# A graph network on one core: TensorE gets filler products at the end of each round and in the node stages of the edge-gated layers

## The chip, the cores and the metric

The kernel runs on one core of one Trainium2 chip. The metric is the time of one execution on the device, in microseconds (us). TensorE multiplies matrices, VectorE (DVE) and ScalarE (ACT) work elementwise, GpSimd (POOL) clears and builds index data, SyncE (SP) issues most DMAs.

## The reference

Four graph layers run over one graph of 3125 nodes with 64 features and 53125 edges. Each starts with a layer norm and a ReLU and ends with `x = x + layer(h)`.

```python
# 1. relational layer, twice: gather, weigh, sum by target, GRU
t = einsum('nd,rde->rne', output, weight)
swh = segment_sum(t[rel_type, src] * norm, dst); hstate = gru(swh, hstate)
# 2. signed GCN, twice   3. spline conv, twice: gathered rows times edge weights, summed by target
# 4. edge-gated layer, five times
h = leaky(x @ W1[l] + b1[l]) @ W2[l] + b2[l]
e = leaky(edge_attr @ We1[l] + be1[l]) @ We2[l] + be2[l]
agg = segment_sum(h[src] * e * dot_scale[l], dst)
out = x + agg * res_w[l]
x = (out - mean) * rsqrt(var + eps) * ln_g[l] + ln_b[l]
```

## The kernel before, in words

The program is a series of blocks. In each block every engine has its own list of instructions and waits on semaphores of the others; between blocks all engines meet at a barrier (`rejoin`). Two kinds of block alternate.

A **round** goes over the edges once: six rounds are written by `weighted_pass` (two relational, two signed, two spline), five by `edge_gated_pass`. With this data each runs once per layer. A round takes 25 chunks of edges. TensorE gathers node rows with one-hot products (line 801, bf16, the table split in three bf16 parts), DVE weighs the messages, and TensorE sums them by target with products against a widened one-hot tile `dsthot` (line 815, in the edge-gated rounds line 2042). The edge-gated rounds also compute the gate: hidden products at lines 2005 and 2007, gate products at line 2018. At a round's end TensorE has done its last sum, while DVE still adds the last chunk's sums to `acc` (line 820) and works out the next window (`next_windows`, lines 718 to 732); then comes the barrier.

A **node stage** lies between two rounds and turns sums into the next table. The one that matters here is `edge_gated_nodes(post, l)`. It is built three times: before the first edge-gated round (`post` false), in a loop for l = 1 to 4, and after the last round (`l` None). Its parts on TensorE, in order:

- line 1775 (only with `post`): 25 fp32 products that turn the sums round; their weights are `node_cols(acc01, b)`, every 25th column of `acc`. DVE adds them to `y` in four quarters (1816) and computes the layer norm in two halves (336 to 348, 1821, 1824; ACT does a part at 364).
- Then, unless `l` is None, a pipeline over seven chunks of four 125-node tiles (the last has one tile): transposes of `y` (1198), ACT copies them to `h_t` (1205), first product (1751, 500 columns), ACT adds the bias (1806), DVE applies the leaky ReLU (1861), second product (1760), DVE adds a bias (1866) and splits the rows in three bf16 parts (1877 and 1879). TensorE starts the pipeline when the first half of `y` is ready (`y_ready`, set by line 1824).

TensorE's order in the pipeline is written out:

```python
turn_y(0)
for c in range(len(C4)):
    if c + 1 < len(C4):
        turn_y(c + 1)
    first_product(c)
    if c >= 1:
        second_product(c - 1)
second_product(len(C4) - 1)
```

In the trace an fp32 product stands as two records, an fp32 transpose or a bf16 product as one.

Of the kernel before, what the change touches and what calls it, by code (L numbers as in the profile page):

```python
# [6 lines left out]
BF16 = mybir.dt.bfloat16  # L7
# [37 lines left out]
def gnn_kernel(nc, a, out):  # L45
    ctx = ExitStack()
    with ctx:
        def sb(name, shape, dt=F32):
            return ctx.enter_context(nc.sbuf_tensor(name, shape, dt))
# [59 lines left out]
        ident2 = sb("ident2", [128, D])  # L109
        degsel = sb("degsel", [128, 3])  # L110
        epsc = sb("epsc", [128, 1])
        iota_i = sb("iota_i", [128, WIN], I32)
        iota0 = sb("iota0", [128, WIN])
        attr_row = sb("attr_row", [TP, CH], I32)
# [153 lines left out]
        with nc.Block() as block:  # L268
            @block.gpsimd
            def _(pool):  # L270
                nc.gpsimd.memset(eg_all[:], 0.0).then_inc(cleared, 1)
                nc.gpsimd.memset(ident[:], 0.0).then_inc(pool_done, 1)
                nc.gpsimd.iota(iota_i[:], pattern=[[1, WIN]], base=0, channel_multiplier=0).then_inc(pool_done, 1)
                nc.gpsimd.iota(code_i[:], pattern=[[SL, REL]], base=1, channel_multiplier=1).then_inc(pool_done, 1)
                nc.gpsimd.iota(addr[:], pattern=[[SL * AG, CH], [0, CT]], base=0,
                               channel_multiplier=0).then_inc(pool_done, 1)
                nc.gpsimd.iota(attr_row[:], pattern=[[TP, CH]], base=0, channel_multiplier=1).then_inc(pool_done, 1)
                pool.wait_ge(pool_done, 1)
                nc.gpsimd.affine_select(out=ident[:], in_=ident[:], compare_op=ALU.not_equal, fill=1.0,
                                        base=0, pattern=[[-1, 128]], channel_multiplier=1).then_inc(pool_done, 1)  # L280
                pool.wait_ge(pool_done, 6)

            @block.vector
            def _(v):
                for t in (y_all, b_rz, w1pn, off, turn_no, spl_root):
                    nc.vector.memset(t[:], 0.0).then_inc(dve_done, 1)
                nc.vector.memset(ones_row[:], 1.0).then_inc(dve_done, 1)
                nc.vector.memset(epsc[:], LN_EPS).then_inc(dve_done, 1)
                v.wait_ge(pool_done, 6)
                nc.vector.tensor_copy(iota0[:], iota_i[:]).then_inc(dve_done, 1)  # L290
                nc.vector.tensor_copy(code_p[:], code_i[:]).then_inc(dve_done, 1)
                nc.vector.tensor_tensor(ident2[:], ident[:, 0:D], ident[:, D:2 * D], op=ALU.add).then_inc(dve_done, 1)
                nc.vector.tensor_reduce(degsel[:], ident[:].rearrange("p (q k) -> p k q", q=4)[:, 0:3, :],
                                        AX, ALU.add).then_inc(dve_done, 1)
                v.wait_ge(dve_done, 12)

            @block.sync
            def _(sp):
                n = 0
                for k, name in enumerate(("src", "dst", "edge_type_3")):  # L300
                    sp.dma_start(raw_i[:, k, :], a[name].rearrange("(c i) -> c i", c=CH)).then_inc(loads, 16)
                for k, v in ((3, a["edge_weight"]), (2, a["edge_weight1"].rearrange("e o -> (e o)"))):
                    sp.dma_start(raw_f[k], v.rearrange("(c p t) -> c p t", c=CH, t=CT)).then_inc(loads, 16)
                sp.wait_ge(loads, 16 * 5)

            @block.scalar
            def _(act):
                act.dma_start(x[:], a["x"].rearrange("(p b) c -> p b c", b=TB)).then_inc(loads2, 16)
                act.dma_start(wrel[:], a["L0_gnn_weight"].rearrange("r d e -> d r e")).then_inc(loads2, 16)
                act.wait_ge(cleared, 1)  # L310
                act.dma_start(gru_nat[:, 0], a["L0_gnn_w_ih"].rearrange("(g d) e -> d g e", g=3)).then_inc(loads2, 16)
                act.dma_start(gru_nat[:, 1], a["L0_gnn_w_hh"].rearrange("(g d) e -> d g e", g=3)).then_inc(loads2, 16)
                bi, bh = a["L0_gnn_b_ih"].unsqueeze(0), a["L0_gnn_b_hh"].unsqueeze(0)
                act.wait_ge(dve_done, 2)
                act.dma_start(b_rz[D:D + 1, :], bi[:, 0:2 * D]).then_inc(loads2, 16)
                act.dma_start(w_hh[D:D + 1].rearrange("p g e -> p (g e)"), bh).then_inc(loads2, 16)
                act.dma_start(b_in[:], bcast_rows(a["L0_gnn_b_ih"][2 * D:3 * D], TP)).then_inc(loads2, 16)
                act.dma_start(gb[:, 0:1], a["L0_gnn_gamma"].unsqueeze(1)).then_inc(loads2, 16)
                act.dma_start(gb[:, 1:2], a["L0_gnn_beta"].unsqueeze(1)).then_inc(loads2, 16)
                n = 9  # L320
                for k, s in enumerate("pn"):
                    act.dma_start(w1_nat[:, k], a[f"L1_gnn_W1{s}"]).then_inc(loads2, 16)
                    act.dma_start(w2_nat[:, k], a[f"L1_gnn_W2{s}"]).then_inc(loads2, 16)
                    act.dma_start(b1pn[:, k], bcast_rows(a[f"L1_gnn_b1{s}"], TP)).then_inc(loads2, 16)
                    act.dma_start(b2pn[:, k], bcast_rows(a[f"L1_gnn_b2{s}"], TP)).then_inc(loads2, 16)
                    n += 4
                act.wait_ge(loads2, 16 * n)
# [385 lines left out]
            rejoin()  # L713


        def next_windows(v):

            nc.vector.tensor_scalar(turn_no[:, 1:2], turn_no[:, 0:1], 1.0, None, ALU.add).then_inc(windows_set, 1)
            v.wait_ge(windows_set, 1)
            nc.vector.tensor_scalar(off[:, 2:3], turn_no[:, 1:2], lev_w[:], float(WIN), ALU.is_ge, ALU.mult)  # L720
            nc.vector.scalar_tensor_tensor(turn_no[:, 0:1], turn_no[:, 1:2], lev_w[:], turn_no[:, 1:2],
                                           ALU.is_lt, ALU.mult).then_inc(windows_set, 1)
            v.wait_ge(windows_set, 2)
            nc.vector.tensor_tensor(off[:, 1:2], off[:, 0:1], off[:, 2:3], op=ALU.add).then_inc(windows_set, 1)
            v.wait_ge(windows_set, 3)

            nc.vector.scalar_tensor_tensor(off[:, 0:1], off[:, 1:2], span_w[:], off[:, 1:2],
                                           ALU.is_lt, ALU.mult).then_inc(windows_set, 1)
            v.wait_ge(windows_set, 4)
            nc.vector.tensor_scalar(win_f[:], first_row[:], off[0:1, 0:1], float(N), ALU.add, ALU.min).then_inc(windows_set, 1)  # L730
            v.wait_ge(windows_set, 5)
            nc.vector.tensor_copy(win_row[:], win_f[:]).then_inc(windows_set, 1)
            v.wait_ge(windows_set, 6)
# [103 lines left out]
        def sweep(eng, turn):  # L837

            turn((None, 0), 0)
            with eng.Fori(0, (CH - 3) // 2) as i:  # L840
                turn((i, 1), 1)
                turn((i, 2), 0)
            turn((None, CH - 2), 1)
            turn((None, CH - 1), 0)
# [37 lines left out]
        def weighted_pass(lev, stage, attr_part, dst_from, hot_from, turn_attr):  # L882
# [20 lines left out]
            with nc.Block(no_gpsimd_drain=True) as block:  # L903
# [173 lines left out]
                def _(pe):  # L1077
# [53 lines left out]
                    hots_here((None, 0), 0)  # L1131
                    gather((None, 0), 0)
                    sweep(pe, turn)

                @block.scalar
                def _(act):
# [599 lines left out]
        def edge_gated_nodes(post, l):  # L1736


            with nc.Block() as block:
                @block.tensor  # L1740
                def _(pe):
# [28 lines left out]
                    if post:  # L1770
                        for c, (b0, b1) in enumerate(QUARTERS):
                            if c >= 2:
                                pe.wait_ge(y_added, c - 1)
                            for b in range(b0, b1):
                                m = nc.tensor.matmul(ps[0:TP, c % 2, (b - b0) * D:(b - b0 + 1) * D],  # L1775
                                                     node_cols(acc01, b), ident2[:], start=True, stop=True)
                            m.then_inc(sums_turned, 1)
                    if l is not None:
                        turn_y(0)
                        for c in range(len(C4)):  # L1780
# [6 lines that stand above are left out]
# [127 lines left out]
        def edge_gated_pass(lev):  # L1914
# [11 lines left out]
            with nc.Block(no_gpsimd_drain=True) as block:  # L1926
# [70 lines left out]
                def _(pe):  # L1997
# [60 lines left out]
                    hidden((None, 0), 0)  # L2058
                    sweep(pe, turn)
                    scatter((None, CH - 1), 1)  # L2060

                @block.vector
                def _(v):
# [99 lines left out]
```

## Time and profile before

| | |
|---|---|
| median of 3 runs | 3938.93 us (3933.96 to 3944.36) |
| the profiled execution's own time | 3943.07 us |
| its span, first to last instruction | 3941.4 us |
| TensorE busy (matmul) | 3504.6 us, 89% |
| TensorE busy (weight load) | 3064.5 us, 78% |
| VectorE busy | 2594.9 us, 66% |
| ScalarE busy | 1449.5 us, 37% |
| granted TensorE clock, mean | 0.891 of 2.4 GHz |

PEclk in the views below is the share of full speed that was granted to TensorE: 1.00 is 2.4 GHz, 0.50 is 1.2 GHz. A matmul's busy time runs to its modelled end, so a row's time is a little longer than the distance to the next row's start.

### The profile page before, as it was taken

What the parts mean: (1) busy time and instruction counts of PE and PEld (TensorE: products, weight loads), DVE (VectorE), ACT (ScalarE), POOL (GpSimd) and SP (SyncE); (2) the same over time, 40 slices, a digit from 0 to 9 for tenths busy, and PEclk for the clock granted to TensorE, in tenths of its full rate; (3) what the DMA queues carried; (4) which work ended last, traced back from release to release, by engine and by line L of the source; (5) the groups of instructions that cost most, each with busy time, mean ns of one, the idle gap of its engine ahead of it and who ended that gap; (6) DMA issues with size and microseconds to landing.
All of it is one profiled execution on the core that took longest, in us unless ns stands there. A gap on an engine that the chain in (4) does not pass through costs nothing. (4 is left out here: it accounts for less than half of the span.)

```text
span 3941.4 us, 130149 instructions
## 1 busy us (share of the span) xinstructions
PE 3504.6 (89%) x53732; PEld 3064.5 (78%) x53732; DVE 2594.9 (66%) x4650; ACT 1449.5 (37%) x1751; POOL 742.3 (19%) x502
## 2 busy tenths in 40 slices
PE   6657998799689989979989889979988998998997
PEld 5646998699679989968878768858867876886886
DVE  5647884465445554467657668858877876886886
ACT  1003221333233243344434235525534543553553
POOL 1754750372057047000000000000000000000000
PEclk9877997799589999979979879969988996996998
DMA  1234551465078656538736426616644662662664
GB/s 56 117 27 124 169 155 47 128 194 166 1 233 267 226 162 187 179 122 298 274 99 208 158 97 213 214 61 217 210 136 145 217 210 74 207 215 82 206 217 151
DMA packets 266779, 637.25 MB, mean 162 GB/s; under 512 B 60495, under 2 KB 96651, under 8 KB 266411
## 3 DMA queue, kind: packets, MB, share of 16 engines
q1 hardware_dynamic: 224200, 554.52, 42.6%
q10 hardware_dynamic: 23232, 66.49, 4.5%
q0 software_dynamic: 19200, 14.12, 1.9%
q8 instruction: 111, 1.82, 0.2%
q14 instruction: 36, 0.29, 0.0%
HBM read 557.52 MB, written 81.46 MB: 162 GB/s over the span
## 5 line engine op out<-in xcount | busy, mean ns | idle before, releaser
L792 ACT CAST dsthot<-hot 128x816 f32<-128x816 bf16 (+3 forms) x550 | 672.5, 1223 | 773.2 <-PE ps L2042 417.2
L801 PEld LDWEIGHTS ps<-parts,codes 125*128 125x128 bf16 x15000 | 624.1, 99 | 213.7 <-issue 150.5
L815 PE MATMUL ps<-dsthot,msg 128*64 128x136 f32 (+1 forms) x7500 | 701.7, 285 | 10.6 <-ACT dsthot L792 3.7
L801 PE MATMUL ps<-parts,codes 125*128 125x64 bf16 (+1 forms) x15000 | 693.6, 205 | 16.1 <-SPq L946 16.1
L815 PEld LDWEIGHTS ps<-dsthot,msg 128*64 128x64 f32 (+1 forms) x7500 | 598.8, 155 | 40.6 <-ACT dsthot L792 19.4
L996 DVE TENSOR_TENSOR msg<-ps,pay_on 128x768 f32<-128x768 f32 (+1 forms) x400 | 396.6, 991 | 304.5 <-PE ps L801 284.3
L875 POOL DMA_INDIRECT attr_slots<-attr_in,addr x425 | 539.7, 1270 | 154.1 <-issue 128.3
L801 PE MATMUL ps<-parts,hot 125*128 125x64 bf16 (+1 forms) x13125 | 473.9, 198 | 42.3 <-DVE hot L771 32.3
L801 PEld LDWEIGHTS ps<-parts,hot 125*128 125x128 bf16 x13125 | 454.0, 99 | 66.0 <-DVE hot L771 33.4
L2018 PEld LDWEIGHTS ps<-acc,parts 64*128 64x128 f32 x6250 | 391.3, 191 | 65.3 <-issue 65.3
L2018 PE MATMUL ps<-acc,parts 64*128 64x64 f32 x6250 | 425.9, 280 | 12.9 <-DVE parts L2067 12.6
L2042 PE MATMUL ps<-dsthot,msg 128*64 128x136 f32 x6250 | 431.9, 284 | 2.7 <-DVE msg L2105 2.7
L2067 DVE SCALAR_TENSOR_TENSOR parts<-parts 128x896 f32<-128x896 f32 x250 | 256.4, 1025 | 248.0 <-ACT parts L1980 248.0
L2042 PEld LDWEIGHTS ps<-dsthot,msg 128*64 128x64 f32 x6250 | 368.4, 137 | 16.4 <-issue 3.8
L2085 DVE TENSOR_TENSOR msg<-ps,acc 128x448 f32<-128x448 f32 x500 | 263.9, 569 | 34.2 <-PE ps L2018 22.6
L2005 PE MATMUL ps<-parts,acc 64*128 64x512 f32 x500 | 252.2, 585 | 35.6 <-issue 25.8
L2105 DVE TENSOR_TENSOR msg<-ps,msg 128x448 f32<-128x448 f32 x500 | 263.9, 569 | 8.6
L2095 DVE TENSOR_TENSOR msg<-msg,pay_on 128x448 f32<-128x448 f32 x500 | 263.5, 569 | 0.2
L1896 POOL MEMSET acc<- 128x3261 f32 x5 | 14.1, 2817 | 1323.9 <-PE ps L1775 1322.5
L1978 ACT ACTIVATE parts<-ps,acc 128x512 f32<-128x512 f32 x250 | 158.6, 634 | 284.9 <-PE ps L2007 284.9
L792 ACT CAST dsthot<-wide 128x1768 f32<-128x1768 bf16 (+2 forms) x104 | 130.4, 1256 | 317.3 <-PE ps L815 164.2
L2007 PE MATMUL ps<-parts,acc 64*128 64x384 f32 x500 | 230.1, 541 | 0.0
(290 smaller groups left out, 3530.0 us busy)
## 6 DMA issues: line engine op xcount, KB each, us to landing
hot<-dst_hots SPq DMA_DIRECT2D x202, 442.0 KB, 4.9
codes<-src_hots SPq DMA_DIRECT2D x202, 416.0 KB, 3.3
hot<-dst_hots SPq DMA_DIRECT2D x202, 408.0 KB, 5.9
codes<-src_hots SPq DMA_DIRECT2D x202, 384.0 KB, 3.7
parts<-attr_turned SPq DMA_DIRECT2D x127, 448.0 KB, 3.8
codes<-rel_rows SPq DMA_DIRECT2D x50, 800.0 KB
pay<-pay_dram SPq DMA_DIRECT2D x277, 87.5 KB, 4.2
codes<-src_rows SPq DMA_DIRECT2D x25, 800.0 KB
```

The costliest lines, as they stand in the source:

```text
L792: return nc.scalar.copy(dsthot[:, s, 0:b1 - b0, :], dst16[q][:, b0 * WIN:b1 * WIN].rearrange("p (n w) -> p n w", w=WIN))
L801: m = nc.tensor.matmul(where(b - b0), hot_tile(r, b), table[:, b, k, r * width:(r + 1) * width], start=(r == 0 and k == 0), stop=(r == mas ...
L815: m = nc.tensor.matmul(o, lhs(b - b0), dsthot[:, s, b - b0, :], start=begin, stop=end)
L875: nc.gpsimd.indirect_dma_start(out=attr_slots[:, :], out_offset=bass.IndirectOffsetOnAxis(ap=addr[:, c, t:t + 1], axis=0), in_=attr_in[:, ...
L996: nc.vector.tensor_tensor(message(k, 2 * D).rearrange("p n (k c) -> p n k c", k=2), g.rearrange("p n (k c) -> p n k c", k=2), w.unsqueeze( ...
L2005: nc.tensor.matmul(ps[:, HA, 0:n * SL], eg[0:D, C_WE1:C_WE1 + 2 * D], attr_t[0:D, q, g0 * SL:(g0 + n) * SL], start=True, stop=True)
L2018: m = nc.tensor.matmul(ps[:, EA + t % 2, (t // 2) * D:(t // 2 + 1) * D], hid_e[r:r + D, k, hid_at(k, t // 4, (t % 4) // 2), :], eg[r:r + D ...
L2042: m = nc.tensor.matmul(ps[r:r + D, SA + q, 0:WIN], msg[:, k, (t % 2) * 7 * D + (t // 2) * D:(t % 2) * 7 * D + (t // 2 + 1) * D], dsthot[:, ...
L2067: nc.vector.scalar_tensor_tensor(t, t, 0.1, t, ALU.mult, ALU.max).then_inc(hid_ready, 1)
L2085: m = nc.vector.tensor_tensor(ms[j], rows(EA, j), eg[:, C_BE2:C_BE2 + D].unsqueeze(1).to_broadcast([128, ns[j], D]), op=ALU.add)
L2095: m = nc.vector.tensor_tensor(ms[j], ms[j], row_bc(pay_on[:, q, 2, b0 + j:b1:2], D), op=ALU.mult)
L2105: m = nc.vector.tensor_tensor(ms[j], rows(GA, j), ms[j], op=ALU.mult)
```

## The change

A new tile `filler` of 128 x 512 bf16 is set to ones at the start (one more memset, so a wait counts to 13). `keep_busy(bank, count)` issues `count` products of that tile with itself (128 rows, 128 weight columns, 512 columns) into one PSUM bank, which nothing reads. Ten of them, and a wait for their end, follow the last sum of every round (both `weighted_pass` and `edge_gated_pass`). Twenty, without a wait, stand in `edge_gated_nodes` behind the 25 products of line 1775, where `post` is true and `l` is not None, that is in four node stages.

```diff
+        filler = sb("filler", [128, 512], BF16)
...
+                nc.vector.memset(filler[:], 1.0).then_inc(dve_done, 1)
...
-                v.wait_ge(dve_done, 12)
+                v.wait_ge(dve_done, 13)
...
+        def keep_busy(bank, count):
+
+            for _ in range(count):
+                m = nc.tensor.matmul(ps[:, bank, :], filler[:, 0:128], filler[:, :], start=True, stop=True)
+            return m
...
@@ -1131,6 +1139,8 @@
                     gather((None, 0), 0)
                     sweep(pe, turn)
+                    keep_busy(0, 10).then_inc(pe_step, 1)
+                    pe.wait_ge(pe_step, 1)
...
@@ -1775,6 +1785,8 @@
                             m.then_inc(sums_turned, 1)
+                        if l is not None:
+                            keep_busy(4, 20)
                     if l is not None:
                         turn_y(0)
...
@@ -2058,6 +2070,8 @@
                     sweep(pe, turn)
                     scatter((None, CH - 1), 1)
+                    keep_busy(0, 10).then_inc(pe_step, 1)
+                    pe.wait_ge(pe_step, 1)
```

TensorE's program from the end of an edge-gated round into the node stage of the loop (each row: line, operation, names, form and count). Before:

```order
L2042 MATMUL ps<-dsthot,msg 64x136 x25
L1926 UNCONDITIONAL_BRANCH
L2126 REGISTER_ALU
L2126 COMPARE_AND_BRANCH
L2125 REGISTER_ALU
L2125 COMPARE_AND_BRANCH
L1740 UNCONDITIONAL_BRANCH
L1775 MATMUL ps<-ident,acc 125x64 x25
L1198 MATMUL ps<-ident,y 64x125 x8
L1751 MATMUL ps<-h_t,acc 128x500
```

The same place in the changed kernel, whose lines are numbered 8 to 12 higher here:

```order
L2054 MATMUL ps<-dsthot,msg 64x136 x25
L721 MATMUL ps<-filler 128x512 x10
L1938 UNCONDITIONAL_BRANCH
L2140 REGISTER_ALU
L2140 COMPARE_AND_BRANCH
L2139 REGISTER_ALU
L2139 COMPARE_AND_BRANCH
L1750 UNCONDITIONAL_BRANCH
L1785 MATMUL ps<-ident,acc 125x64 x25
L721 MATMUL ps<-filler 128x512 x20
L1208 MATMUL ps<-ident,y 64x125 x8
L1761 MATMUL ps<-h_t,acc 128x500
```

Nothing moved; ten filler products stand ahead of the barrier, and twenty between the turned sums and the transposes of `y`.

## Rows read from the trace of the kernel before

A row by stretch has the stretch (us from the span's start), its length, then busy time and number of instructions of PE, PEld, DVE, ACT and POOL (Rows 6: PEld alone, Rows 7 and 8: PE alone), the granted clock, the DMA share and GB/s. A row of the timeline has its start, the time it covers, engine, line, operation, names, form and count, and in brackets the idle time before it and what ended that.

**Rows 1.** The profile's page, head of the first two parts

```profile
span 3941.4 us, 130149 instructions
...
PEclk9877997799589999979979879969988996996998
```

**Rows 2.** Busy time by stretch (last looped node stage, next round's start), with clock

```profile
3592.30:3598.50 6.20, 0.00 (x0) 0.00 (x0) 5.75 (x26) 4.37 (x14) 2.82 (x1) 0.50 0.00 0
3598.50:3628.70 30.20, 29.95 (x89) 17.86 (x89) 19.25 (x48) 8.70 (x16) 0.00 (x0) 0.50 0.00 0
3633.60:3644.60 11.00, 8.49 (x71) 5.93 (x72) 3.10 (x5) 4.50 (x6) 0.00 (x0) 0.50 0.06 9
```

**Rows 3.** Timeline of TensorE: that node stage, and one restart after another

```profile
3305.83 1.19 PE L2005 MATMUL ps<-parts,acc 64*128 64x512 f32 x1 [8.74 <-issue]
...
3580.33 11.92 PE L1775 MATMUL ps<-ident,acc 128*125 128x64 f32 x50 [4.40 <-PEq L236]
3598.55 1.88 PE L1198 MATMUL ps<-ident,y 125*64 125x125 f32 x8 [6.30 <-DVE y L1824]
...
3603.29 2.03 PE L1751 MATMUL ps<-h_t,acc 64*128 64x500 f32 x2
3605.25 1.94 PE L1760 MATMUL ps<-acc,hid_t 128*125 128x64 f32 x8
...
3607.95 2.03 PE L1751 MATMUL ps<-h_t,acc 64*128 64x500 f32 x2
```

**Rows 4.** Timeline of VectorE in the pipeline of the same stage

```profile
3600.93 1.02 DVE L1824 TENSOR_TENSOR y<-h,acc 125x832 f32<-125x832 f32 x1
...
3606.07 0.68 DVE L1861 SCALAR_TENSOR_TENSOR hid_t<-hid_t 128x500 f32<-128x500 f32 x1 [2.19 <-ACT hid_t L1806]
3607.23 0.43 DVE L1866 TENSOR_TENSOR h<-ps,acc 125x256 f32<-125x256 f32 x1 [0.48 <-PE ps L1760]
...
3609.26 0.29 DVE L1877 CAST parts<-wide 125x256 bf16<-125x256 f32 x1
...
3630.22 0.22 DVE L1866 TENSOR_TENSOR h<-ps,acc 125x64 f32<-125x64 f32 x1
...
3631.45 0.20 DVE L1877 CAST parts<-wide 125x64 bf16<-125x64 f32 x1
```

**Rows 5.** Timeline at the round's end: TensorE's last sums, VectorE's last instruction

```profile
3574.32 1.61 PE L2042 MATMUL ps<-dsthot,msg 128*64 128x136 f32 x24 [0.54 <-DVE msg L2105]
...
3578.18 0.17 DVE L732 CAST win_row<-win_f 1x25 int32<-1x25 f32 x1
```

**Rows 6.** Weight loads of line 1775 either side of a fall of the clock

```profile
2582.40:2583.00 0.60, 0.60 (x3) 1.00 0.00 0
2583.00:2583.60 0.60, 0.60 (x4) 0.52 0.00 0
```

**Rows 7.** TensorE by stretch around two rises (line 801; transposes of line 1619)

```profile
1101.50:1105.00 3.50, 3.47 (x33) 0.50 1.04 306
1105.00:1108.40 3.40, 0.54 (x9) 0.99 1.02 283
...
1671.70:1678.50 6.80, 5.30 (x21) 0.50 0.18 71
1678.50:1681.90 3.40, 1.42 (x6) 1.00 0.00 0
```

**Rows 8.** TensorE by stretch in the signed node stage, around a fall

```profile
1388.30:1395.20 6.90, 5.60 (x40) 1.00 0.10 41
1395.20:1398.60 3.40, 1.68 (x12) 1.00 0.00 0
1398.60:1402.00 3.40, 1.13 (x5) 0.50 0.00 0
```

**Rows 9.** Timeline of TensorE there: like products at full clock

```profile
1389.10 1.04 PE L1529 MATMUL ps<-w2pn,hid_t 128*125 128x128 f32 x8
...
1391.09 0.65 PE L1519 MATMUL ps<-ident,wide 125*128 125x125 f32 x4 [0.38 <-DVE wide L1591]
```

## The prediction, made before the changed kernel was run

> **What bounds the kernel now.** I read the page first. Its line of granted clocks [rows 1] shows the rounds near full speed and dips between them, so I took the stretches between rounds with their clock, then the timeline of one node stage, engine by engine, and last the places where the clock rises or falls. A change that adds only idle products can gain nothing but clock, so two questions decide: where is TensorE slow and waited for, and does a filler reach that place.
>
> The place is the pipeline of the looped node stage. Before it TensorE stands idle for 6.30 us until DVE has the first half of `y` [rows 3]; then for 30.2 us TensorE is busy 29.95 us at granted clock 0.50, 1.2 GHz, while DVE is busy 19.25 us and ACT 8.70 us [rows 2]. TensorE bounds it: from one first product to the next it takes 4.66 us (3603.29 to 3607.95) [rows 3]. There are four such stages, with the same 6.3 us and 30 us each, and the twenty fillers stand exactly in that idle slot.
>
> **The twenty fillers: cost.** They start at 3592.2, when the 11.92 us of line 1775 end, and the transposes are wanted at 3598.55 [rows 3]: a slot of 6.3 us. At 1.2 GHz 33 bf16 products of 128 columns took 3.47 us [rows 7], so one of 512 columns takes 4 x 0.105 = 0.42 us; at 2.4 GHz half, 0.21 us. All twenty slow: 8.4 us. But they are dense, and after dense work the clock rose: line 801, which began at 1101.53, was at 1.00 from 1105.0, 3.5 us later, and line 1619 after 5.3 us of work [rows 7]. I take 4.5 us: 10.7 fillers slow, 9.3 fast (2.0 us), 6.5 us together, 0.2 us over the slot. With 3.5 us they take 6.0 us and fit; with 5.3 us, 6.9 us, 0.6 us over.
>
> **The twenty fillers: gain.** The pipeline then begins at 2.4 GHz. What is late next is DVE. For a chunk it does the leaky ReLU (0.68 us), then the bias and the split, from 3607.23 to 3609.55, 2.32 us; with 0.05 us between, 3.05 us [rows 4]. TensorE at full clock needs, for a chunk, four transposes 0.65 us and eight second products at most 1.04 us (the like ones of the signed stage, which have twice our columns [rows 9]), and for the first product half of 2.03 us [rows 3]: 2.7 us. So DVE sets the pace.
>
> I lay it out from the first transpose, T. DVE is free for the first leaky ReLU when line 1824 ends at 3601.95 [rows 4], T + 3.4; by then the first product is out and biased. TensorE's chain to the second one and its bias put DVE's second leaky ReLU at T + 4.7 to 5.4, and the first chunk's split ends at T + 7.8. Four more steps of 3.05 us end at T + 20.0; the sixth chunk with the short leaky ReLU adds 2.7 us, the last one-tile chunk 1.43 us (3630.22 to 3631.65) [rows 4]. DVE ends at T + 24.1. Now it ends at 3631.65, T + 33.1. That is 9.0 us saved, and the barrier and the next round come by as much earlier, since nothing else in the stage runs so long. Less the 0.2 us: 8.8 us a stage, **35 us** over four.
>
> **Does the clock hold?** This is the step I am least sure of. In the signed node stage TensorE, busy 5.60 of 6.90 us with products of the same sort, kept 1.00; then, busy 1.68 of 3.40 us, it was taken to 0.50 [rows 8]. In the pipeline it would be busy 2.7 us of 3.05, but the first product uses only 64 of 128 rows, and the last chunks leave it waiting for DVE. By my layout TensorE runs ahead in the first ten microseconds, with no gap over 0.5 us; the thin part comes after about T + 12, and there a slow clock costs little, because a second product at 1.94 us still ends before DVE asks for it, one chunk later. So I take the whole gain as the likeliest.
>
> **A rule on transposes.** The rise at 1678.5 came with nothing on TensorE but the transposes of line 1619 since 1673.2 [rows 7], so here transposes did count as work. The Trainium skill (TensorE: Matmul & The Clock Gate, Part 4) says that the full clock does not engage for transpose-mode products, since they do not count as busy in the same way. By the row the four transposes of a chunk help to hold the clock; by the rule they don't, which would be rival B. The row is of this kernel, so I go by it.
>
> **The ten fillers.** They add 2.1 us of TensorE behind the last sums, which end at 3575.9, so until 3578.1; DVE ends at 3578.35 [rows 5] and the barrier waits for it. Cost nothing, with a cover of 0.3 us; were it gone by as much, eleven rounds would pay 3 us. The gain is small too. After the edge-gated rounds comes line 1775, and it does not care: three of its weight loads began in 0.6 us at 1.00, and four in the next 0.6 us at 0.52 [rows 6]. Its weights are strided columns, and their loading seems to set its pace. The same kind of load opens the other node stages. Only the stages with wider products behind it (the second GRU stage, the first signed one) could keep some speed for a few microseconds, 0 to 3 us each; I take 1 us in all. The start of a round stays as it is: there TensorE ran 11.0 us at 0.50 [rows 2], and no filler stands before it. The memset at the start is one small instruction beside waits for loads.
>
> **The sum.** 35 + 1 = 36 us. From the profiled execution's own 3943.07 us (span 3941.4 [rows 1]) that is 3907; this execution lay 4.1 us above the median of the runs, so on the median 3903 us.
>
> **The rivals.**
>
> B, the clock falls early in the pipeline. It speaks for it that in all of the pipeline before, TensorE was busy without pause and was not raised [rows 2], and that the fall in [rows 8] came with TensorE half busy. Each microsecond at full clock then gives back (4.66 - 3.05)/4.66 = 0.35 us; held for 4 to 8 us that is 1.4 to 2.8 us, less 0.2 us of overrun: 1 to 3 us a stage, 5 to 11 us in all, centre 3931.
>
> C, the slower side: the clock does not rise in the fillers. They then take 8.4 us in a slot of 6.3 us, and the transposes, and behind them the whole TensorE-bound pipeline, start 2.1 us later, four times: +8.5 us, 3947. It decides against the change once the rise comes so late that the overrun is more than what is given back; at a rise after 5.3 us the overrun is only 0.6 us. Both dense stretches of [rows 7] rose by then, hence a small chance.
>
> D, the longer TensorE program disturbs its fetching of instructions. At one restart behind the loop's jump TensorE came 8.74 us after its last product, put down to issue, against 4.40 us before line 1775 [rows 3]; DVE's longer tail in that stage (3.0 against 2.4 us) explains 0.6 of the 4.3 us. One more such 3.7 us at each of eleven rounds' ends would be +41 us; with the gain of A it comes out near 3944, without it at 3980. The new instructions lie in a straight line behind the old ones, so I hold it for unlikely.
>
> **How the numbers follow.** A measurement of this kernel can tell about 0.3%, 12 us, from no change. A, as summed: 0.60, and its own range is 3896 to 3912 (7 to 9.5 us a stage, 0 to 6 us at the round ends). B 0.27, C 0.08, D 0.05. Faster by over 0.3%, under 3927: all of A and a B that holds long, 0.64. Within: most of B, and C, 0.30. Slower: D and a C with the round ends uncovered, 0.06. The range runs from A's low end, 3893, to 3934, where most of B is in; it leaves out C, D and the tails, 0.2.
>
> **What would show it.** In the profile after: granted clock 1.00 from within the fillers; the stretch from first transpose to DVE's last split 24 us long instead of 33; the first products 3.05 us apart, the longest wait there DVE's no more but TensorE's on DVE; line 1775 still 11.9 us long; DVE's last instruction of a round still the last before the barrier, and the round's start still slow. I am wrong if the clock is back at 0.50 within a few microseconds of the first transpose, or if the transposes start over a microsecond later than DVE's line 1824.

## The result, and the profile after

The changed kernel takes 3895.26 us (median of 4 runs, 3890.13 to 3902.59), against 3938.27 us before (median of 4): a ratio of 0.989 with a 95% interval of 0.987 to 0.992. A second measurement (after_again, below) gave 0.991 (0.989 to 0.993). The forecast was 3903 us. The profiled execution took 3890.13 us, with a span of 3888.4 us; its granted clocks stand against [rows 1].

```profile
span 3888.4 us, 130526 instructions
...
PEclk9987997699789999979979969979998998997998
```

The last looped node stage again, by stretch, with the columns of [rows 2]: the fillers at half and at full clock, the pipeline while the clock is up, its rest, and the start of the round behind it.

```profile
3545.30:3548.70 3.40, 3.34 (x8) 1.21 (x8) 3.19 (x20) 2.15 (x8) 2.72 (x1) 0.50 0.00 0
3548.70:3551.40 2.70, 2.58 (x12) 0.98 (x10) 2.46 (x7) 2.12 (x7) 0.00 (x0) 1.00 0.00 0
3551.40:3565.80 14.40, 13.46 (x70) 7.71 (x70) 13.09 (x32) 7.93 (x15) 0.00 (x0) 1.00 0.00 1
3565.80:3574.90 9.10, 5.20 (x20) 4.42 (x20) 8.30 (x26) 0.55 (x2) 0.00 (x0) 0.50 0.00 0
3580.40:3591.40 11.00, 9.93 (x95) 8.69 (x97) 5.28 (x9) 3.80 (x4) 0.00 (x0) 0.50 0.15 43
```

Where [rows 2] had TensorE busy 29.95 of 30.2 us at 0.50, the clock now rises 3.4 us into the fillers and stays up for 14.4 us of the pipeline. The timeline of TensorE there (the lines of the program have moved by about ten: 1775 is now 1785, 1198 is 1208, 1751 is 1761, 1760 is 1770, 1824 is 1836, 1861 is 1873, 1877 is 1889; line 721 is the filler):

```profile
3528.99 2.10 PE L721 MATMUL ps<-filler 128*128 128x512 bf16 x9 [0.16 <-issue]
3533.22 11.92 PE L1785 MATMUL ps<-ident,acc 128*125 128x64 f32 x50 [2.12 <-PEq L237]
3545.36 5.92 PE L721 MATMUL ps<-filler 128*128 128x512 bf16 x19 [0.22 <-issue]
3551.43 1.04 PE L1208 MATMUL ps<-ident,y 125*64 125x125 f32 x8 [0.16 <-DVE y L1836]
...
3557.05 1.10 PE L1761 MATMUL ps<-h_t,acc 64*128 64x500 f32 x2
3558.08 1.08 PE L1770 MATMUL ps<-acc,hid_t 128*125 128x64 f32 x8
...
3565.72 1.94 PE L1770 MATMUL ps<-acc,hid_t 128*125 128x64 f32 x8 [0.46 <-DVE hid_t L1873]
```

The transposes wait 0.16 us for `y`, so the fillers end just in time, and line 1770 now waits for VectorE, 0.21 to 0.62 us at a time, where before TensorE had one wait of 0.16 us for it in the whole pipeline, ahead of its last product. (One filler record is missing in each block.) VectorE in the same stage, against [rows 4]:

```profile
3559.09 0.68 DVE L1873 SCALAR_TENSOR_TENSOR hid_t<-hid_t 128x500 f32<-128x500 f32 x1
...
3562.04 0.68 DVE L1873 SCALAR_TENSOR_TENSOR hid_t<-hid_t 128x500 f32<-128x500 f32 x1
...
3564.99 0.68 DVE L1873 SCALAR_TENSOR_TENSOR hid_t<-hid_t 128x500 f32<-128x500 f32 x1
...
3574.69 0.20 DVE L1889 CAST parts<-wide 125x64 bf16<-125x64 f32 x1
```

It has no idle time between chunks; they come 2.95 us apart instead of 4.66. VectorE ends 23.46 us after the first transpose, before 33.10 us. At the round's end the fillers are done at 3531.1, and VectorE's last instruction, now line 740, ends at 3531.24, so the barrier comes no later, with 0.15 us to spare; beside [rows 5]:

```profile
3531.07 0.17 DVE L740 CAST win_row<-win_f 1x25 int32<-1x25 f32 x1
```

Where the 53.0 us between the two spans went, by pieces of the program (T1 to T5 are the first transposes of `y` in the five edge-gated node stages; T1's stage stands ahead of the loop and has no fillers). The last two columns belong to experiments below.

```
piece, us                          before     after  nodes_only  round_start
start to first gated node stage    649.56    646.03      651.48       652.08
to second gated node stage         352.05    353.20      352.09       353.08
second gated node stage             99.91     91.71       99.97        98.97
to T1                             1165.74   1161.42     1165.47      1163.36
T1 to T2                           333.37    329.59      333.37       328.06
T2 to T3                           334.90    325.66      321.86       320.47
T3 to T4                           331.46    321.93      321.42       320.67
T4 to T5                           331.56    321.89      323.60       320.79
T5 to the end                      342.81    336.98      333.24       332.26
```

The pipelines of the four stages with fillers (those behind T2 to T5) are 9.65 to 9.68 us shorter, together 38.6; in one of them the transposes began 0.4 us late. Besides there are 8.2 us in the second gated node stage, 4.3 us between it and T1, and 2.4 us before it. These 14.9 us ahead of T1 are for the most part the luck of one execution: in the seven profiles of kernels that have the round-end fillers and nothing else ahead of T1, T1 came at 2252.36 us (this one, the earliest) to 2276.07 us, 2265.3 on average, and in the three without them at 2267.26 to 2273.20 us, 2269.8 on average. In the five edge-gated rounds the two kernels come out about even: the clock there rises between 10 and 20 us after a round begins, after 19.5, 18.7, 11.8, 11.1 and 10.9 us before and after 10.2, 19.3, 11.6, 10.1 and 19.6 us now, and a late rise costs about 3.7 us (325.66 against 321.93 us from T to T). So by its early rise the first round gains 3.8 us on the kernel before, and by its late one the last round loses 3.8 us. What happens in the second gated node stage is seen in its first 20 us, first before, then after:

```profile
1001.61:1021.61 20.00, 20.00 (x82) 20.00 (x83) 4.57 (x7) 1.65 (x2) 0.00 (x0) 0.53 0.00 1
```

```profile
999.23:1019.23 20.00, 16.27 (x103) 16.01 (x103) 8.16 (x13) 4.07 (x6) 0.00 (x0) 1.00 0.00 1
```

Before, the clock fell 1.0 us after the stage began; now it stayed up for 20.2 us, though no filler stands in it.

### The profile page after: what moved, and what is told of

It is laid out like the page before. It is cut to its first block and busy times, and to the rows that moved or that the text cites. A ratio compares the mean times of both kernels' runs of the same rounds, so it can differ in the third digit from the quotient of the medians.

```text
span 3888.4 us, 130526 instructions
## 1 busy us (share of the span) xinstructions
PE 3490.3 (90%) x53907; PEld 3046.2 (78%) x53922; DVE 2592.6 (67%) x4651; ACT 1448.0 (37%) x1751; POOL 749.1 (19%) x502
## 5 line engine op out<-in xcount | busy, mean ns | idle before, releaser
L823 PE MATMUL ps<-dsthot,msg 128*64 128x136 f32 (+1 forms) x7500 | 699.9, 285 | 10.2 <-DVE msg L1012 2.6
L2099 DVE TENSOR_TENSOR msg<-ps,acc 128x448 f32<-128x448 f32 x500 | 263.7, 569 | 35.0 <-PE ps L2030 22.9
```

Source lines behind the costliest of these rows:

```text
L823: m = nc.tensor.matmul(o, lhs(b - b0), dsthot[:, s, b - b0, :], start=begin, stop=end)
L2099: m = nc.vector.tensor_tensor(ms[j], rows(EA, j), eg[:, C_BE2:C_BE2 + D].unsqueeze(1).to_broadcast([128, ns[j], D]), op=ALU.add)
```

## Experiments

My theory was that the whole gain is the four node-stage pipelines at full clock, and that what lies in the second gated node stage is luck of the moment. The rival theory gives the round-end fillers a share as well. Further rivals concern what in the fillers does it. The runs are compared by their ratio to the kernel before on the same chip.

**Each part alone.** Kernel nodes_only leaves the round-end fillers out:

```diff
-                    keep_busy(0, 10).then_inc(pe_step, 1)
-                    pe.wait_ge(pe_step, 1)
```

> Leaves out the ten fillers and their wait at the end of all eleven rounds, keeps the twenty in the four looped node stages. Theory 1 (the two kinds of filler work apart from each other, each through the clock of the stage right behind it): the four stages, first transpose to VectorE's last split, stay at 23.5 us, the stage as a whole 9.6 us shorter than before, four times 38.5 us; the second GRU stage, which the changed kernel ran at full clock for some 20 us, is back at its old length, 8 us longer. So 3938 - 38 = 3900 us. Theory 2 (the round's fillers carry the clock over the barrier and the turned sums into the pipeline): the node fillers start cold and save less, under 20 us in all, over 3918 us. In the trace the clock at the start of the twenty fillers decides: it was at 0.50 there in the changed kernel too, so I expect theory 1.

Measured: 0.9916 (0.9902 to 0.9929), 3909.32 us. All four pipelines end 23.44 to 23.48 us after T, as with both parts. The second gated node stage falls back to 99.97 us. The stages are as theory 1 had them; the median lies 9 us above its 3900.

Kernel round_ends_only leaves the twenty out:

```diff
-                            keep_busy(4, 20)
```

> Leaves out the twenty fillers of the node stages, keeps the ten at each round's end. Theory 1: the pipelines of the four node stages are slow again (33.1 us from the first transpose to VectorE's last split); only the second GRU stage gains, some 8 us, and the start of the second signed round perhaps 2 us: 3938 - 10 = 3928 us. Theory 2 (the round's fillers do much of the work): under 3918 us. A third theory, that the 8 us of the GRU stage in the one profiled execution were luck of the moment at which the clock is taken down: then this kernel's runs spread, and the mean gain is 3 us or less, 3935 us.

Measured: 1.0000 (0.9987 to 1.0013), 3944.41 us. The stages take 33.10 us again, and in spite of the fillers the clock fell 0.6 us after the second gated node stage began:

```profile
1014.40:1034.40 20.00, 20.00 (x81) 20.00 (x82) 4.57 (x7) 1.65 (x2) 0.00 (x0) 0.51 0.00 1
```

Theory 1 had expected 3928 us and was wrong there; the third one is the nearest, and the eleven runs do spread, from 3930.86 to 3957.89 us. So the node-stage fillers carry the gain, and the hold in that stage isn't something that the round-end fillers bring every time.

**Is it the clock, or something else that fillers do?** Kernel half_rows has the same twenty instructions in the node stages, on 64 rows instead of 128 (`rows=64` makes both operands `filler[0:64]`):

```diff
-                            keep_busy(4, 20)
+                            keep_busy(4, 20, rows=64)
```

> The twenty fillers of the node stages use 64 of the 128 rows of the array (same number, 512 columns, same place); all else as in the changed kernel. Theory 1 (what raises the clock is that the filler does more work in the array than the stage's own products, which kept TensorE busy for 30 us without a rise, half of their time on 64 rows): no rise within the fillers, they take 20 x 0.43 = 8.5 us, the transposes start 2.2 us later than with idle time there, and the pipeline is slow: 33.1 us. That is 3895 + 4 x (9.6 + 2.2) = 3942 us. Theory 3 (any TensorE that is busy without a pause is raised): as the changed kernel, 3895 us.

Measured: 1.0031 (1.0019 to 1.0044), 3954.70 us, slower than before. By stretch (fillers, then pipeline) and on the timeline:

```profile
3594.00:3602.60 8.60, 8.60 (x21) 2.77 (x20) 8.02 (x32) 5.06 (x16) 2.82 (x1) 0.50 0.00 0
3602.60:3632.80 30.20, 29.97 (x90) 17.88 (x89) 17.02 (x42) 8.10 (x14) 0.00 (x0) 0.50 0.00 1
```

```profile
3593.99 8.71 PE L721 MATMUL ps<-filler 64*128 64x512 bf16 x20
```

The same count and the same columns, back to back for 8.6 us, left the clock at 0.50 in all four stages; the transposes came 2.27 us later and the pipelines took 33.09 to 33.10 us. The narrower rows bring about rival C of the prediction. The run shows that the gain comes through the clock, and that an overrun is paid in full. The Trainium skill (TensorE: Matmul & The Clock Gate, Part 1) says that the start costs a time and not a number of products: what is issued in the first microseconds runs at 1.2 GHz, everything after at 2.4 GHz. The full fillers agree (the rise came 3.4 us after the first one in the change's last looped stage); the half-row ones, 8.6 us without a rise, do not, and the measurement decides.

**Is half of it enough?** Kernel ten has ten products in each node stage:

```diff
-                            keep_busy(4, 20)
+                            keep_busy(4, 10)
```

> Ten fillers instead of twenty in the node stages, all else as in the changed kernel. The changed kernel ran eight slow fillers (3.4 us) before the clock rose. Theory 1: ten end after about 3.9 us, and 2.3 us of idle time follow before the transposes. The rise comes in some stages only just before the fillers' end, and in others not at all; with the idle time behind it the clock may go again in the pipeline's first microseconds. I expect a part of the gain, on average half: 3895 + 19 = 3914 us, with stages of 23.5 us beside stages of 33 us. A rival (a rise once made lasts over the pipeline anyway): all stages at 23.5 us, 3896 us; and if ten never do, 3934 us.

Measured: 1.0003 (0.9992 to 1.0013), 3945.41 us: all of the gain is gone, which no theory had said. The third stage by stretch (fillers; idle; pipeline), with its restart:

```profile
3262.40:3265.70 3.30, 3.24 (x9) 1.10 (x8) 3.09 (x20) 2.05 (x7) 2.65 (x1) 0.65 0.00 0
3265.70:3268.10 2.40, 0.00 (x0) 0.00 (x0) 2.16 (x6) 1.81 (x6) 0.00 (x0) 1.00 0.00 0
3268.10:3301.00 32.90, 29.95 (x89) 17.87 (x89) 21.70 (x56) 9.03 (x17) 0.00 (x0) 0.50 0.00 0
```

```profile
3268.48 1.88 PE L1208 MATMUL ps<-ident,y 125*64 125x125 f32 x8 [2.84 <-DVE y L1836]
```

The clock did rise, in all four stages, and was lost again between 0.8 us before and 0.6 us after T, behind 2.35 to 3.07 us of idle time. The pipelines ended 32.57 to 33.11 us after T. Here raising the clock was not enough; the fillers have to reach up to the work.

**What does an overrun cost?** Kernel forty has `keep_busy(4, 40)` there.

> The change with 40 products instead of 20 in each of the four looped node stages, round-end fillers kept. It asks what an overrun of the slot costs, and whether more fillers hold the clock longer. Twenty take 5.9 us and fill the slot to within 0.2 us; twenty more at full clock take 20 times 0.213 = 4.3 us, and put the transposes off by 4.2 us. Theory 1 (the pipeline behind the transposes keeps the full clock on its own and is bound by VectorE, so an overrun is paid in full and brings nothing): from the first turned tile to the transposes 22.4 us instead of 18.2, pipeline 23.4 us as before, four stages cost 16.8 us: ratio 0.9909 + 0.0043 = 0.995, some 3918 us. Rival (the later transposes find nodes of VectorE further ahead, so the pipeline shortens by part of the overrun, to 21 us or less): 3908 us or less.

Measured: 0.9947 (0.993 to 0.9965), 3918.75 us. The fillers take 9.5 to 10.8 us; from the first turned tile to T it is 21.6 to 22.9 us instead of 18.2, and the pipelines still end 23.42 to 23.43 us after T. The overrun of 3.4 to 4.7 us a stage is paid in full and brings nothing, as theory 1 had it.

**The same cure in other places.** Three kernels add fillers to the change, and the change ran beside them.

> The change as it is, on the chip of this call, as the yardstick for the three kernels beside it. Earlier it gave 0.989 of the kernel before (0.987 to 0.992), against 0.992 for its node-stage fillers alone and 1.000 for its round-end fillers alone. Theory 1 (all of the gain is in the node stages, and what the profile of the change showed beyond them, a second node stage of the first part held at full clock for 20 us, was luck of the moment): 0.9915, some 3908 us. Theory 2 (the round-end fillers add some 9 us where both are there): 0.989, some 3898 us. The two lie hardly further apart than such a ratio is uncertain, so the profile counts too: theory 1 lets the second gated node stage fall to half clock early in some profiles, theory 2 in none.

Measured: 0.9909 (0.9889 to 0.9928), 3902.05 us. The second gated node stage lost its clock 1.6 us after it began, and took 99.56 us. The ratio lies between the two theories; that the hold is missing speaks for the first.

Kernel first_stage_too fills the slot ahead of T1:

```diff
+                        if not post:
+                            keep_busy(4, 48)
                         turn_y(0)
```

> The change with one more filler block: 48 products ahead of the first transposes of the first edge-gated node stage, which stands ahead of the loop and has no fillers so far. TensorE idles 13.0 us there and then turns y at half clock; from the transposes to VectorE's last division 34.97 us pass. Theory 1 (the fillers raise the clock wherever they fill the slot up to the transposes; 48 products are 8 slow ones of 0.42 us and 40 fast ones of 0.21 us, 11.9 us of the 13.0): the stage goes from 34.97 to some 24.5 us, 10 us less than the change as it is, ratio lower by 0.0026. Rival (this stage is bound by something other than TensorE, for it is fed from other transfers): the fillers raise the clock, the stage stays above 33 us, no gain. Second rival: the fillers overrun the slot, and the transposes come 1 to 5 us later; a gain of 5 to 9 us stays.

Measured: 0.9881 (0.9859 to 0.9903), 3889.09 us. On the timeline:

```profile
2241.91 12.31 PE L721 MATMUL ps<-filler 128*128 128x512 bf16 x47 [4.66 <-PEq L237]
2254.06 1.02 PE L1208 MATMUL ps<-ident,y 125*64 125x125 f32 x8
```

The pipeline went from 34.97 to 23.43 us, 11.5 us less. But the fillers could only start behind a barrier, 4.66 us into the slot of 13.0 us that I had read as free, so the transposes came 3.8 us late: the second rival, with 7.7 us net. By my estimate about thirty products would fit (some ten in the 4.05 us to the rise, twenty at 0.21 us behind it); I did not run that.

Kernel round_start puts ten products into the idle 2.48 us behind a round's first products:

```diff
                     hidden((None, 0), 0)
+                    keep_busy(0, 10)
                     sweep(pe, turn)
```

> The change with ten more filler products in each edge-gated pass, between the first hidden product of a round and its first gates, where TensorE idles 2.48 us. In all kernels so far the clock rises 10 to 20 us after such a round begins, in some rounds near 10 and in some near 19. Theory 1 (a round's start is too thinly filled to raise the clock, and what is missing is this gap): the rise comes within 10 us in all five rounds, the rounds whose rise came at 19 us gain some 4 us each, two of five on average, and 1 to 2 us come from the others: 8 to 12 us less than the change. Rival (the fillers at half clock take 4.2 us where 2.48 us are free): each of five rounds begins 1.7 us later, and the earlier rise gives 0 to 4 us back: within 8 us of the change, either side.

Measured: 0.9879 (0.986 to 0.9899), 3890.76 us. A round's start by stretch, up to the rise and behind it, and the fillers:

```profile
3583.00:3587.90 4.90, 4.57 (x11) 1.48 (x13) 1.18 (x2) 2.71 (x3) 0.00 (x0) 0.50 0.00 0
3587.90:3602.50 14.60, 13.60 (x236) 10.87 (x236) 9.51 (x18) 6.36 (x8) 0.00 (x0) 1.00 0.40 113
```

```profile
3585.32 3.41 PE L721 MATMUL ps<-filler 128*128 128x512 bf16 x9 [0.33 <-issue]
```

In all five rounds the clock now rises 3.6 to 5.0 us after the start, instead of 10 to 20, and from T2 to T5 it is 320.5 to 320.8 us from one T to the next, against 321.9 with an early and 325.7 with a late rise (table above). The fillers don't fit their slot: the first gates begin 5.72 us after the round does, where they began 4.53 us after it, so 1.2 us are paid, and the earlier rise more than gives them back. So the scatter of these rounds in the other profiles comes with the moment of the rise, and it is gone in this one.

Kernel gru_gaps fills the idle slots between the groups of the two gated node stages:

```diff
+                    def fill(count):
+                        for _ in range(count):
+                            nc.tensor.matmul(ps[:, 3, 0:256], filler[:, 0:128], filler[:, 0:256], start=True, stop=True)
...
                         if q >= 2:
+                            fill(16 if q == 2 else 11)
                             pe.wait_ge(ht_ready, 2 * q - 2)
...
+                    fill(11)
                     turn(len(CG) - 1)
```

> The change with fillers of 256 columns in the three idle slots of each of the two gated node stages of the first part: 16 in the slot of 2.9 to 3.7 us ahead of the third group's gates, 11 in the slot of 2.66 us ahead of the fourth group's, 11 in the slot of 2.70 us ahead of the last transposes. At half clock one should take 0.21 us (half of the 0.42 us of 512 columns), so all lie within their slots. Theory 1 (the clock is lost in the idle slots, as in the profile of the change where it fell at 1019.4 us, right behind the slot of 3.73 us, and not in the dense gates): where the clock is up as the stage begins it now stays up to the last transposes, the second stage takes some 87 us against 91.7 us held to the slot and 99.9 us not held; where it is down, the fillers and the transposes ahead of them raise it, 11 gate tiles go from 1.49 to 0.96 us each, 5.8 us less. Two stages: 8 to 12 us less than the change. Rival (the clock falls in the barrier ahead of the stage and these fillers are too few to raise it): no gain in the first stage, and none in the second unless it begins at full clock: within 3 us of the change.

Measured: 0.9895 (0.9879 to 0.9912), 3896.82 us. The first of these stages went from 92.0 to 85.4 us, the second to 95.8 us, from 99.6 in the change run beside it. The ratio shows half of these 10 us; its interval holds all of them and none. The slot ahead of the third group's gates, and the next one (line 1332 is the filler, 1307 the first product of a gate tile):

```profile
668.95 2.70 PE L1332 MATMUL ps<-filler 128*128 128x256 bf16 x16
672.08 0.79 PE L1307 MATMUL ps<-w_ih,acc 128*125 128x192 f32 x2 [0.42 <-ACT h_t L1361]
...
678.62 1.37 PE L1332 MATMUL ps<-filler 128*128 128x256 bf16 x11
682.16 0.79 PE L1307 MATMUL ps<-w_ih,acc 128*125 128x192 f32 x2 [2.17 <-ACT h_t L1361]
```

In the first of the two stages the clock rose at 670.57 us, 1.6 us into the fillers, and the gate products behind take 0.79 us instead of the 1.03 they take at half clock. The second slot's eleven fill only 1.37 us of it at full clock and leave 2.17 us idle.

In the second stage the fillers did not raise the clock. The rise stands at 1015.32 us, 0.03 us ahead of the first of them, and they only helped to keep it:

```profile
1015.35 1.91 PE L1332 MATMUL ps<-filler 128*128 128x256 bf16 x16
```

```profile
1015.30:1028.90 13.60, 10.19 (x73) 9.31 (x72) 6.58 (x12) 3.67 (x7) 0.00 (x0) 1.00 0.00 1
```

Kernel round_start has no filler in that stage and shows the same rise, 22.8 us after the stage began in both. Gates alone had kept TensorE busy at half clock for 18.9 us; then it did nothing but transposes of `h` (line 1321), the clock rose at 1027.95 us, and behind the idle slot that follows, which nothing fills there, it was lost again 3.4 us later:

```profile
1007.50:1026.40 18.90, 18.90 (x79) 18.90 (x79) 4.57 (x7) 1.65 (x2) 0.00 (x0) 0.50 0.00 0
1028.00:1031.10 3.10, 0.17 (x2) 0.00 (x0) 2.35 (x5) 1.47 (x3) 0.00 (x0) 1.00 0.01 3
```

```profile
1026.39 1.78 PE L1321 MATMUL ps<-ident,h 125*64 125x125 f32 x8
```

**All together, and once more without the round ends.** Kernel all_four is the change with the three additions; no_round_ends is that without the round-end fillers; nodes_again repeats nodes_only.

> The change plus the three additions that were each tried alone: 48 products ahead of the first edge-gated node stage's transposes, ten at the start of each edge-gated round, and those in the idle slots of the two gated node stages of the first part. Against the change on the same chip (0.9909) they gave 0.9881, 0.9879 and 0.9895. They lie in different stages. Theory 1 (the gains add up): 0.9909 - 0.0028 - 0.0030 - 0.0014 = 0.9837, some 3874 us. Rival (a part of the three gains is one and the same, for a late rise in a round start depends on what came before it, and the first-stage fillers alter that too): 0.986 to 0.988, some 3885 us.

Measured: 0.9829 (0.9814 to 0.9843), 3874.85 us. The gains add up (0.9837 was the sum). This kernel and the next one are the fastest here, and nothing measured tells them apart.

> The kernel with all additions, without the ten products at the end of each round. Theory 1 (the round-end fillers bring nothing of their own; alone they gave 1.000): the same as with them, within 0.0015. Theory 2 (they keep the clock from falling in some executions as the second gated node stage begins, worth 8 us where it works, which one profile in two of the kernels with them showed): 4 us slower on average, ratio higher by 0.001, and in this profile the clock falls within 2 us of that stage's beginning.

Measured: 0.9842 (0.9825 to 0.9859), 3874.87 us. Both theories allow for that: the medians are the same, the ratio is 0.0013 higher, and the clock was down 1.4 us before the second gated node stage began.

> The change without its round-end fillers once more, beside the others, for the size of the node-stage fillers' share. Its first ratio was 0.9916 (0.9902 to 0.9929), the full change's two were 0.9891 and 0.9909. Theory 1 (the node-stage fillers are the whole gain, 4 stages by 9.65 us less the later transposes where there are any): 0.991 again, some 3904 us. Theory 2 (the round ends add 4 to 9 us in the presence of the node-stage fillers): 0.992, some 3908 us.

Measured: 0.9928 (0.9914 to 0.9942), 3912.52 us, nearer theory 2. Its profile caught something that no other stage showed, rival B of the prediction. In the last looped stage the clock rose in the fillers and fell 4.3 us after T (transposes to the fall; behind it; line 1768 is the second product):

```profile
3577.40:3581.70 4.30, 3.82 (x18) 1.81 (x17) 4.06 (x9) 3.02 (x7) 0.00 (x0) 1.00 0.00 0
3581.70:3592.00 10.30, 10.30 (x34) 6.49 (x34) 5.95 (x15) 2.92 (x5) 0.00 (x0) 0.50 0.00 0
```

```profile
3581.62 1.82 PE L1768 MATMUL ps<-acc,hid_t 128*125 128x64 f32 x8 [0.21 <-DVE hid_t L1871]
```

That stage ended 30.45 us after T, 7.0 us later than its like. Of 36 looped stages in the nine profiled kernels with twenty full fillers there, 35 ended 23.41 to 23.48 us after T, and this one did not.

**What the round ends are worth.** Three comparisons: alone 1.0000; in the presence of the twenty 0.9900 against 0.9922 (two runs each, averaged); in the presence of all additions 0.9829 against 0.9842. The mean over the three is 0.0012, 4.6 us, and the single ones are hardly surer than they are large. The two averages of T1 given above differ by 4.5 us the same way, with 24 us between the extremes. The profiles give a part of it a place. In the ten of kernels with round-end fillers, the clock fell 0.6 to 2.4 us after the second gated node stage began in seven, and after 19.7 to 20.2 us in three, which is worth 8 us. In the four without (the kernel before among them) it fell after 1.0 and 0.6 us, and in two kernels already 1.9 and 1.4 us before the stage began. So the fillers put the fall off a little, and now and then by a whole stretch of gates. Three in ten by 8 us is 2.4 us on average. What decides in a single execution stays open, as does the rest of the 4.6 us.

## Why the prediction was right

**Place and mechanism.** As predicted: the clock rises within the fillers, the pipeline turns from TensorE's pace to VectorE's, line 1785 keeps its 11.92 us, and the barrier at the round's end isn't moved. half_rows shows that it is the clock, ten that the fillers must reach up to the transposes. The fillers at the round's end left 0.15 us of cover, where 0.3 us were predicted.

**The twenty's cost.** 0.2 us a stage was predicted; from the first turned tile to T it was 18.22 to 18.23 us before and 18.22 to 18.66 us with the fillers, so 0 to 0.4 us, and mostly 0. Over the 36 looped stages with twenty full fillers, the nine kernels together, the rise came 1.8 to 4.9 us after the first filler (predicted 4.5). The cover, VectorE's work on `y`, is as long as predicted.

**The twenty's gain.** A pipeline of 24.1 us was predicted and 23.46 measured. VectorE's step was the term that was off: 2.95 us where I had 3.05, because its leaky ReLU overlaps the next instruction by 0.08 us, which the start-to-start times show and my adding up of durations did not. Four such steps are 0.4 us of the difference; the first chunk, done at T + 7.6 where I had 7.8, and the short sixth step (2.56 against 2.7 us) are the rest. Predicted 8.8 us net a stage, measured 9.6 (38.6 less the 0.4 of the late one, over four); 35 became 38.

**Does it hold.** The step of which I was least sure held: 14.3 to 17.1 us behind T in 35 stages, and the fall then cost little, since at half clock the last second products (1.94 us) still fit into VectorE's 2.95 us. Rival B was real but rare, one stage in 36. Its price was set too low: I had 1.4 us given back for four microseconds held, and 2.65 us were measured (33.10 to 30.45). The Trainium skill (TensorE: Matmul & The Clock Gate, Part 4) says that transposes do not count as busy in the same way. By that rule B would have been the usual case here; it came in one stage of 36, with transposes 0.59 of each 2.95 us. No run took the transposes out of the pipeline, so that they count isn't shown there; the rise behind the transposes of `h` in round_start (1027.95 us, above) speaks for it.

**The ten.** I had 1 us in all. The comparisons say 0 to 9 us, 4.6 on average. The step that failed in size is that the second gated node stage could keep its speed for "0 to 3 us": in three profiles of ten it kept it for 20 us and was 8 us shorter.

**The sum.** 36 us were predicted against the profiled execution, and the spans differ by 53.0: 38 from the stages, 8.2 from the second gated stage, 6.7 from the other pieces ahead of T1, and next to nothing from the edge-gated rounds. The 38 are the predicted mechanism; of the 14.9 ahead of T1 the averages over other profiles bear out about 4.5, and the rest is that execution's luck. Medians differ by 43 us in the first measurement and by 36 in the second. The forecast of 3903 lies between the stage gain alone (nodes_only, 3909) and the first measurement. That measurement, 3895.26, is at the fast edge of what I had given: the prediction names its low end twice, once as 3896 and once as 3893, and its own terms (38 + 6 us off 3939) make it 3895. The part ahead of T1, with 24 us between profiles of the same code, and the edge-gated rounds move a single execution more than the forecast missed by.

**The rivals.** C was excluded by the rise in all 36 stages and priced by half_rows: 8.5 us predicted, four times 2.27 us, 9.1, in its profile (its median lies 13.2 us above the one before). D did not show: from the last sums to line 1785 TensorE took 4.39 us, 2.10 of fillers and 2.12 of restart in it, against 4.40 us before [rows 3].

## What to carry to other kernels

In this kernel idle products paid where three things met: TensorE bounds what follows, an idle slot of several microseconds stands directly ahead of it, and the fillers end where the slot ends. Fewer left the clock to fall again (ten: nothing), more were paid in full (forty: 4 us a stage), and narrower ones didn't raise it at all (64 rows: slower than before). Once the clock was up, work with waits of up to 0.7 us kept it for 14.3 to 17.1 us in 35 stages of 36, so look first at the small slots ahead of and within stages that still run at half clock; there three more fillings brought another 0.8%.

## What the runs showed of the hardware that was not expected

- Products on 64 rows, back to back for 8.6 us, left the granted clock at 0.50; the same on 128 rows brought it to 1.00 within 1.8 to 4.9 us.
- 2.35 to 3.07 us of idle time behind a rise were enough to lose the clock again at the start of the work behind it, while a running stage of gates kept it for 20 us.
- Keeping the clock and getting it are not the same. The gates that kept 1.00 for 20 us in one profile ran 20 us without a pause at 0.50 in others and did not raise it; in round_start it rose after 18.9 us of them and 1.6 us of transposes.
- The same code showed its rise 10 to 20 us after a round began, from one round to the next. Ten products in an idle slot of 2.48 us brought that to 3.6 to 5.0 us, at a price of 1.2 us.
